# Selection matrices that carry the edge weight, made by VectorE, in the last graph-sum pass

**Trace summary.** The page is one execution under the profiler, slowest core; times in us unless marked ns, Lnnn a source line. Parts: engine busy times, 40 slices in busy tenths (PEclk is TensorE's granted clock), DMA queues, the critical chain, the costliest instruction groups (busy, mean ns, idle before and its releaser), DMA issues. The chain is left out here.

```text
span 10304.9 us, 108519 instructions
## 1 busy us (share of the span) xinstructions
PE 5211.3 (51%) x17665; PEld 3177.8 (31%) x17666; DVE 2894.5 (28%) x6396; ACT 2993.0 (29%) x8921; POOL 3416.3 (33%) x3548
## 2 busy tenths in 40 slices
PE   2334444453444444434444442699981444545589
PEld 1212222222222222312222221588870222223334
DVE  8322222233222222422222225011114111111544
ACT  3133333332233233322233331132221333333212
POOL 0344444425444443444443321200015445442000
PEclk6666666666666666666666665799995666666777
DMA  2422222223222221222222112111114222222000
GB/s 86 111 66 58 58 58 58 57 58 91 66 58 58 58 57 49 84 74 64 59 58 55 49 46 98 60 45 61 54 60 122 67 63 70 59 62 63 0 15 18
DMA packets 319707, 632.50 MB, mean 61 GB/s; under 512 B 70272, under 2 KB 200760, under 8 KB 317848
## 3 DMA queue, kind: packets, MB, share of 16 engines
q0 software_dynamic: 173872, 475.54, 16.5%
q1 hardware_dynamic: 138344, 149.65, 4.6%
q10 hardware_dynamic: 7440, 6.82, 0.2%
HBM read 534.38 MB, written 97.76 MB: 61 GB/s over the span
## 5 line engine op out<-in xcount | busy, mean ns | idle before, releaser
L947 POOL DMA_INDIRECT rows<-table,ix x2352 | 2256.6, 959 | 3004.3 <-issue 2975.8
L1150 PE MATMUL acc<-rows,hot 128*128 x5268 | 2050.1, 526 | 1520.7 <-issue 1164.2
L1150 PEld LDWEIGHTS acc<-rows,hot 128*128 128x128 f32 x5268 | 1083.9, 242 | 2429.3 <-issue 2336.8
L1090 ACT ACTIVATE apart<-iota,ndrel 128x128 f32<-128x128 f32 x2640 | 939.6, 395 | 1795.6 <-issue 1533.9
L1067 DVE COPY accs<-acc x228 | 98.6, 432 | 3551.6 <-PE acc L1152 3409.8
L1285 PE MATMUL acc<-rows,hot 128*128 x1756 | 730.0, 562 | 659.9 <-issue 490.2
L1096 ACT ACTIVATE hot<-apart 128x128 f32<-128x128 f32 x2640 | 755.8, 301 | 1014.3 <-PE acc L1150 630.0
L1207 POOL DMA_INDIRECT rows<-emb,ix x784 | 742.2, 947 | 838.0 <-issue 815.5
L1285 PEld LDWEIGHTS acc<-rows,hot 128*128 128x128 f32 x1756 | 391.1, 263 | 979.7 <-issue 956.0
L1052 DVE TENSOR_TENSOR rows<-rows,pw 128x1024 f32<-128x1024 f32 x588 | 671.7, 1212 | 0.0
L1891 PE MATMUL p<-xt,w 128*128 128x256 f32 x2496 | 563.4, 383 | 99.5 <-ACT xT L1920 59.0
(11 more groups left out here) (374 smaller groups left out, 5181.5 us busy)
## 6 DMA issues: line engine op xcount, KB each, us to landing
rows<-table,ix POOLq DMA_INDIRECT x2352
xg<-slots_in SPq DMA_DIRECT2D x79, 256.0 KB
slots_out<-ys SPq DMA_DIRECT2D x78, 256.0 KB
table<-hs SPq DMA_DIRECT2D x147, 130.0 KB
own_row<-table SPq DMA_DIRECT2D x21, 896.0 KB, 11.0
slots_in<-zsp SPq DMA_DIRECT2D x9, 1664.0 KB, 21.9
xin<-in_x POOLq DMA_DIRECT2D x14, 896.0 KB, 5.6
rows<-emb,ix POOLq DMA_INDIRECT x784
```

The lines of the kernel that those rows point to most:

```text
L947: pool.indirect_dma_start(rows[:, h * GB + k, 0:RW], None, table, bass.IndirectOffsetOnAxis(ap=ix[:, h, k:k + 1], axis=0)).then_inc(landed ...
L1090: nc.scalar.activation(apart[j][:, :], c.iota[:, 0:P], ACT.Abs, bias=c.ndrel[:, ds(q * 2 + j)]).then_inc(parted, 1)
L1150: nc.tensor.matmul(A, hot[j][:, :], row, start=False, stop=False, skip_group_check=True).then_inc(stepped, 1)
```

**Old kernel.**

| | before |
|---|---|
| median of 3 runs | 10319.39 us |
| the profiled execution, its own time | 10306.6 us |
| its span | 10304.9 us |
| mean granted TensorE clock | 0.686 |
| TensorE matmul busy | 5211.3 us (51%) |
| VectorE / ScalarE / GpSimd busy | 2894.5 / 2993.0 / 3416.3 us |

**Computes.**

```python
messages = edge_val[:, None] * embeddings[edge_src]
neighbor_emb = jax.ops.segment_sum(messages, edge_dst, num_segments=embeddings.shape[0])
interaction_emb = neighbor_emb * embeddings
side_emb = (neighbor_emb + interaction_emb) @ W2.T + b2
```

**Patch.** VectorE makes the selection matrix in one operation, `(-column == -destination) * weight`, straight from the tables, pair by pair within each unit; ScalarE no longer makes matrices, and copies each finished unit from PSUM to its tile, overwriting it. For a tile that goes on in a second group, VectorE saves its partial sum (`old`) before the group and adds it back at the start of the next group (`carry_over`). The rows are no longer multiplied; TensorE waits for all seven chunks of a group before its first step. GpSimd's part is the same but for a slice.

```diff
@@ VectorE @@
+                v.tensor_scalar(count[:, :], c.iota[:, 0:P], -1.0, None, ALU.mult)
+                v.memset(old[:, :, :], 0.0)
+                v.memset(accs[:, 0:1, :], 0.0).then_inc(cleared, 1)
...
-                v.memset(accs[:, :, :], 0.0).then_inc(cleared, 1)
+                def carry_over(tile, links):
+
+                    t = accs[:, ds(tile), :]
+                    v.tensor_tensor(t, t, old[:, :, :], ALU.add).then_inc(link, 1)
+                    dve.wait_ge(link, links)
+                    dve.sem_inc(passed[1], 1)
+
                 with dve.Fori(0, NG // 2) as i:
                     for h in range(2):
                         m = i * 2 + h
-                        cols = ds(m * GB, GB)
-
-                        v.tensor_copy(wps[:, h, :], c.ew[:, cols]).then_inc(copied, 1)
-                        dve.wait_ge(copied, m + 1)
+                        low, high = tiles_of(dve, m)
+                        before = dve.value_load(c.units[0:1, 3, ds(m)], min_val=0, max_val=NT - 1)
+
+                        dve.wait_ge(kept, m + low + 2)
+                        dve.sem_inc(passed[1], 1)
+                        carry_over(before, m + 1)
+                        v.tensor_copy(old[:, :, :], accs[:, ds(low), :]).then_inc(saved, 1)
+                        with dve.Fori(low, high) as n:
+                            with dve.Fori(*pairs_of(dve, m + n)) as l:
+                                p = i * GB + (h * GP + l)
+                                for j in range(2):
+                                    dve.wait_ge(stepped, (p + n) * 2 + (j + 1))
+                                    v.tensor_scalar(hot[j][:, :], count[:, :], c.ndrel[:, ds((p + n) * 2 + j)],
+                                                    c.ew[:, ds(p * 2 + j)], ALU.is_equal, ALU.mult).then_inc(hot_made, 1)
                         for k in range(CHUNKS):
                             dve.wait_ge(landed[h][k], (i + 1) * 16 * CHUNK)
-                            four = slice(k * CHUNK, (k + 1) * CHUNK)
-                            slots = slice(h * GB + k * CHUNK, h * GB + (k + 1) * CHUNK)
-                            r = rows[:, slots, :]
-                            w = wps[:, h, four].rearrange("p (s o) -> p s o", o=1)
-                            v.tensor_tensor(r, r, w.to_broadcast([P, CHUNK, D]), ALU.mult).then_inc(weighed, 1)
-
+                        dve.sem_inc(passed[1], 1)
                         v.tensor_copy(ix[:, h, :], c.idx[:, ds((m + 2) * GB, GB)]).then_inc(index_put, 1)
-                        with dve.Fori(*tiles_of(dve, m)) as n:
-                            u = m + n
-                            dve.wait_ge(summed, u + 1)
-
-                            dve.wait_ge(kept, u + 2)
-                            to = accs[:, ds(n), 0:W]
-                            v.tensor_tensor(to, acc[:, ds(u & 1), 0:W], to, ALU.add).then_inc(kept, 1)
+                dve.wait_ge(kept, NU + 2)
+                carry_over(dve.value_load(c.units[0:1, 0, NG - 1:NG], min_val=0, max_val=NT - 1), NG + 1)
@@ ScalarE @@
-                with act.Fori(0, STEPS // 2) as i:
-                    for j in range(2):
-                        s = i * 2 + j
-
-                        act.wait_ge(hot_made, i * 2 + (j + 1))
-                        nc.scalar.activation(apart[j][:, :], c.iota[:, 0:P], ACT.Abs, bias=c.ndrel[:, ds(s)]
-                                             ).then_inc(parted, 1)
-                    for j in range(2):
-                        s = i * 2 + j
-                        act.wait_ge(parted, s + 1)
-
-                        act.wait_ge(stepped, s + 1)
-                        nc.scalar.activation(hot[j][:, :], apart[j][:, :], ACT.Relu, bias=1.0, scale=-1.0
-                                             ).then_inc(hot_made, 1)
+                act.wait_ge(cleared, 2)
+                with act.Fori(0, NG) as m:
+                    low, high = tiles_of(act, m)
+                    act.wait_ge(saved, m + 1)
+                    act.sem_inc(passed[2], 1)
+                    with act.Fori(low, high) as n:
+                        u = m + n
+                        act.wait_ge(summed, u + 1)
+                        act.sem_inc(passed[2], 1)
+                        nc.scalar.activation(accs[:, ds(n), :].rearrange("p o d -> p (o d)"),
+                                             acc[:, ds(u & 1), 0:D].rearrange("p o d -> p (o d)"), ACT.Copy
+                                             ).then_inc(kept, 1)
@@ TensorE @@
+                        for k in range(CHUNKS):
+                            pe.wait_ge(landed[h][k], (i + 1) * 16 * CHUNK)
+                        pe.sem_inc(passed[3], 1)
...
-                                pe.wait_ge(weighed, (p >> 1) + 1)
                                 for j in range(2):
-                                    pe.wait_ge(hot_made, (p + n) * 2 + (j + 3))
+                                    pe.wait_ge(hot_made, (p + n) * 2 + (j + 1))
```

More of the change, by code:

```diff
@@ L1159, in edge_pass @@
 def edge_pass(nc, kit, c, table, accs):
-    W = D
     with kit.stage() as st:
         sb, ps, sem = st.sb, st.ps, st.sem
-        rows = sb("rows", [P, SLOTS, W])
+        rows = sb("rows", [P, SLOTS, D])
         hot = [sb(f"hot{j}", [P, P]) for j in range(2)]
-        apart = [sb(f"apart{j}", [P, P]) for j in range(2)]
         ix = sb("ix", [P, 2, GB], I32)
-        zero = sb("zero", [1, W], BF16)
+        zero = sb("zero", [1, D], BF16)
+        count = sb("count", [P, P])
+        old = sb("old", [P, 1, D])
         acc = ps("acc", [P, 2, 512])
-        wps = ps("wps", [P, 2, GB])
         spare = ps("spare", [P, 1])
         landed = [[st.pool_sem(f"landed{h}_{k}") for k in range(CHUNKS)] for h in range(2)]
[L1178 to L1187, removed]
+        index_put, freed, saved, link = sem("index_put"), sem("freed"), sem("saved"), sem("link")
+        hot_made, stepped = sem("hot_made"), sem("stepped")
+        cleared, summed, kept = sem("cleared"), sem("summed"), sem("kept")
         passed = [sem(f"passed{k}") for k in range(4)]
@@ L1194, in tiles_of, with pairs_of @@
             return low, high + 1
+        def pairs_of(eng, u):
+            l0 = eng.value_load(c.units[0:1, 1, ds(u)], min_val=0, max_val=GP - 1)
+            l1 = eng.value_load(c.units[0:1, 2, ds(u)], min_val=1, max_val=GP)
+            return l0, l1
         with nc.Block() as block:
@@ L1206, in _ @@
                         for k in range(GB):
-                            pool.indirect_dma_start(rows[:, h * GB + k, 0:D], None, table,
+                            pool.indirect_dma_start(rows[:, h * GB + k, :], None, table,
                                                     bass.IndirectOffsetOnAxis(ap=ix[:, h, k:k + 1], axis=0)
@@ L1216, in _ @@
                 v.memset(zero[:, :], 0.0).then_inc(cleared, 1)
+                v.tensor_scalar(count[:, :], c.iota[:, 0:P], -1.0, None, ALU.mult)
+                v.memset(old[:, :, :], 0.0)
+                v.memset(accs[:, 0:1, :], 0.0).then_inc(cleared, 1)
+                dve.wait_ge(cleared, 2)
                 dve.sem_inc(kept, 2)
-                v.memset(accs[:, :, :], 0.0).then_inc(cleared, 1)
-                dve.wait_ge(cleared, 2)
+                def carry_over(tile, links):
[3 more added lines that the diff above has]
+                    dve.sem_inc(passed[1], 1)
                 with dve.Fori(0, NG // 2) as i:
@@ L1263, in _ @@
                 pe.sem_inc(stepped, 2)
-                pe.sem_inc(hot_made, 2)
                 pe.sem_inc(freed, 2)
-                pe.wait_ge(cleared, 1)
+                pe.wait_ge(cleared, 2)
                 with pe.Fori(0, NG // 2) as i:
@@ L1269, in _ @@
                         m = i * 2 + h
+                        for k in range(CHUNKS):
+                            pe.wait_ge(landed[h][k], (i + 1) * 16 * CHUNK)
+                        pe.sem_inc(passed[3], 1)
                         with pe.Fori(*tiles_of(pe, m)) as n:
                             u = m + n
-                            l0 = pe.value_load(c.units[0:1, 1, ds(u)], min_val=0, max_val=GP - 1)
-                            l1 = pe.value_load(c.units[0:1, 2, ds(u)], min_val=1, max_val=GP)
+                            l0, l1 = pairs_of(pe, u)
                             pe.wait_ge(kept, u + 1)
-                            A = acc[:, ds(u & 1), 0:W].rearrange("p o d -> p (o d)")
-                            nc.tensor.matmul(A, zero[0:1, 0:P], zero[0:1, 0:W], start=True, stop=False,
+                            A = acc[:, ds(u & 1), 0:D].rearrange("p o d -> p (o d)")
+                            nc.tensor.matmul(A, zero[0:1, 0:P], zero[0:1, 0:D], start=True, stop=False,
                                              skip_group_check=True)
@@ L1286, in _ @@
                                                      skip_group_check=True).then_inc(stepped, 1)
-                            nc.tensor.matmul(A, zero[0:1, 0:P], zero[0:1, 0:W], start=False, stop=True,
```

(1 more changed line is left out.)

**After the run.** The edit hardly moved the run time (+0.11%).

The change makes the kernel slightly slower: 10328.01 us against 10317.61 us (medians of 40 runs each), a ratio of 1.0011 with a 95% interval of 1.0006 to 1.0016. The profiled executions took 10327.4 us (span 10325.7) and 10306.6 us (span 10304.9); these two single executions lie 20.8 us apart.

The account below looks back on a forecast made before the run. It took the chain of steps, slowed under the gathers by slow issue of ScalarE's instructions, to bound the pass, not GpSimd. Its terms, -126 - 50 + 56 + 20 = -100 us, gave 10220 us, range 10050 to 10400.

Parts of the forecast that it names:

- the sum -126 - 50 + 56 + 20: Whole pass: steps moved under the gathers, TensorE waits regained, serial piece at group starts, first group's wait; together -100 us.
- the gains of 176 us: In the groups: 126 us from more steps under the gathers and 50 us of TensorE's waits for ScalarE regained.
- A change of under 0.2%: Whole kernel: the outcome within 0.2% of the time before, chance 0.08, beside 0.62 faster and 0.30 slower.
- The frame: Whole pass: GpSimd does not bound it; the chain of steps does, at 2.6 us a step under gathers, 1.0 after.
- the weighing which was taken away: VectorE's multiplying of the rows, 8.5 us a group: it goes, but lay off the path.
- puts 4 to 5 more steps of a group under the gathers: Under each group's gathers: one ScalarE instruction fewer per step; each step moved spares 1.0 us of tail, 126 us.
- The 50 us of TensorE's waits: At each group's end, behind the gathers: part of TensorE's 148 us of waits for ScalarE, counted as regained.
- the 0.29 us worked out from wider ones: VectorE's matrix operation in each step: about 0.29 us, from 0.41 us for 256 columns and 1.21 us for 1024.
- The serial piece at each group's start: Group start: VectorE awaits ScalarE's copy, adds the old tile, saves the next, then makes a matrix; 2 us, 56 in all.
- the 4.5 us by which the prediction would have had the kernel end slower: Slower case: VectorE's loop issues as slowly, nothing regained, serial piece 4.5 us a group; 146 us more, 10465 us.
- The wait of the first group for all its rows: Pass start: the first group waits for all of its 35 us of gathers, some 20 us more.

**Why the prediction was wrong.**

It forecast 10220 us, 100 us less; measured are 10 us more. That 10328 us lies within its range, 10050 to 10400, is owed to the width of the range and not to the mechanism: in the sum -126 - 50 + 56 + 20 the gains of 176 us were mis-sized. The middle groups came out even, so all the gains together were as large as the longer start of the groups, 28 x 1.6 = 45 us. A change of under 0.2% had been given a chance of 0.08. Below, a group is one of the 28 rounds of 28 gathers of the pass, a sequencer is the part of an engine that issues its instructions and does waits, register operations and branches itself, and a step shows as two matmul records. Point by point:

- The frame held: GpSimd does not bound the pass, the chain of steps does, and it is slow under the gathers though the engines of the chain are mostly idle (in 35 us of gathers before the change ScalarE is busy 7.5 us and TensorE 12.9 us). That the weighing which was taken away lay off the path agrees with the groups' unchanged time, but no run shows it by itself.
- The step that failed: one ScalarE operation fewer per step "puts 4 to 5 more steps of a group under the gathers", 126 us. Measured: 25.3 matmul records there instead of 24.8, a quarter of a step; without the 1.6 us that the longer start takes out of this stretch, and that the prediction counted apart, it would be 0.9 step (an estimate: the stretch less the start went from 32.3 us for 24.8 records to 30.8 us for 25.3). What was slow was not ScalarE's operations alone but the instructions of its sequencer, register work and branches included: 89% of them took 600 ns or more in the slow part of that stretch, where one takes some 35 ns once the gathers are over. The count that matters is 12 instructions of ScalarE for a pair of steps before against 8 of VectorE after, and behind both stand TensorE's own 9, now 8, a pair, and some 15 more where a tile changes, 54% of which were slow in that stretch already before the change. By these shares the limit passed from ScalarE to VectorE and TensorE together (after the change 57% and 48% are slow). With four idle instructions added to VectorE's loop a group took 60.9 us instead of 57.4; with two taken away 55.6 us, and then 52% of TensorE's register work was slow and 2% of VectorE's; with VectorE's part per step left out altogether 48.9 us, still far from the 26.5 us that the last group, without gathers beside it, took in that kernel.
- ScalarE's 12 were also cheaper than they look. Its first operation waits for no step of TensorE and was done ahead, and its loop ran over all steps without noticing tile borders, while VectorE now loads the bounds of each unit (some 12 instructions). This is argued from the code; what is shown is that 12 instructions a pair on VectorE gave 60.9 us where 12 on ScalarE had given 57.4.
- The 50 us of TensorE's waits that were to be regained behind the gathers did not come: 0.56 us a record there before, 0.57 after. VectorE's operation took 0.35 us, not the 0.29 us worked out from wider ones, and its loop instructions are slower than ScalarE's (220 and 80 ns against 50 and 37 ns), so that a quick pair of steps takes 1.38 us instead of 1.35 us.
- The serial piece at each group's start (ScalarE's copy, VectorE's add and save before its first matrix) was about right: 1.6 us a group, 45 us in all, foreseen 2 us and 56 us; the 4.5 us by which the prediction would have had the kernel end slower did not come. It used up what the shorter loops gave: the rest of the stretch under the gathers ran 6% quicker per record.
- The wait of the first group for all its rows was foreseen at 20 us and costs 6 us. The first step comes 31.4 us later, but the group then takes 25.3 us less: all its rows are there, and fewer of its steps fall under the gathers (this cause is argued from the trace). With the wait put back to chunk by chunk in this group alone, the group was done 7.9 us earlier.

The main cause of the outcome, then: the middle groups take 57.37 us before and 57.36 us after, because under the gathers the sequencers set the pace, TensorE's among them, and what two sequences shorter by 4 and 1 instructions a pair gave, the 1.6 us longer start took. That the length of these sequences counts is shown by the runs with four instructions more and two fewer; that the gain and the loss cancel so closely is chance. The pass is 7.4 us longer by its ends, 6.1 us in the first group and 1.7 us in the last; the 10.4 us between the medians have an interval of 6 to 16.5 us. Why the sequencers are slow under the gathers stays open.

**What to carry to other kernels.**

Where the engines of the chain are idle and "issue" is what ends the idle time, look at the sequencers' own records, per instruction, in that stretch and in a quiet one; if they are slow, count instructions of the loop on every engine of the chain, register work and branches too, and price the change by the longest sequence that is left, not by the one that is shortened. A loop with dynamic bounds that is moved to another engine brings its loads and branches along (some 12 instructions of VectorE for each unit here), so a flat loop that works ahead may do as well as a shorter nested one; here that is argued and not tested alone. A wait for a whole group costs less than its length where what it delays then runs in a better stretch: 31.4 us of delay cost 6.1 us here.

**What the runs showed of the hardware.**

While GpSimd makes gathers of 128 rows at one per 1.25 us, many instructions of the sequencers of ScalarE, VectorE, TensorE and SyncE take about 700 ns (35, 40, 55 and 17 ns in the quiet stretch), mostly from 8 to 12 us after the first gather of a group until 2 to 3 us after the last. From 12 to 35 us after the first gather the share of slow instructions is 89% on ScalarE before the change, 57% on VectorE and 48% on TensorE after it, and 91% on SyncE when it was given useless semaphore additions. Rows of a quarter of the bytes, 25 GB/s against 101, leave a group at 57.4 us. An engine that has little to do is spared (VectorE 2% with two instructions fewer, TensorE 3% with four more on VectorE), as if it drew on instructions already at hand. That is a reading, and no run shows a mechanism. The Trainium skill, Runtime: NRT & Kernel Launch, section Instruction fetch mechanics, says that a taken branch out of the engine's two-page window of instructions costs a fetch. That alone would not give this picture, as SyncE's eight straight semaphore additions are as slow as branches, and the same loops run quickly once the gathers are over. Nor is it shown whether the slowness would be there without the recording of instructions and transfers, on which every trace here rests.

The gathers themselves were hardly held up by the new VectorE operations, 742 us busy before and 745 after. With the 878 selections running they keep their 0.95 us and their 1.25 us distance; the longest beside a selection takes 1.01 us. The copy of the partial sum (256 fp32 columns, 0.29 us, once a group) can hold one up: in 8 of the 28 groups it begins 0.56 to 0.60 us after the second gather, and that gather takes 1.13 to 1.18 us, as after 8625.86 us in the traced start of a group; at other moments of a gather it leaves it at 0.94 to 0.99 us. The Trainium skill, SBUF — State Buffer, section SBUF: two separate sides, describes VectorE operations, the fp32 copy from SBUF to SBUF among them, that take the port shared with GpSimd and stop it from writing descriptors. The copy agrees with it in part, with some 0.2 us a time and 2 us in the pass; the selections show next to nothing of it. Neither is on the path, as the gathers do not bound the pass.
